# One key group moved from behind the weighted sum to in front of the next scores, in the attention stage of a fused Perceiver kernel

## The chip, the cores and the metric

The kernel runs on one core of a Trainium2 chip as a single launch. The metric is the device time of that launch in microseconds (us), as the median of several runs. A profiled execution has its own time, and a span from its first to its last instruction.

## What is computed

Six blocks follow one another on a latent array `x` of 128 rows by 256 columns. The change touches the fourth, a cross-attention of the 128 latents with a context of 12,544 rows, in which query and key go through the same linear layer and a relu, and the key is also the value:

```python
q = relu(einsum('bih,oh->bio', input, W) + b)        # 128 x 256
k = relu(einsum('bjh,oh->bjo', context, W) + b)      # 12544 x 256
scores = einsum('bid,bjd->bij', q, k)
scores = where(context_mask[:, None, :], -inf, scores)
return einsum('bij,bjd->bid', softmax(scores, axis=2), k)
```

The other blocks (an attention over the same context, a banded self-attention, two mixtures of experts and a scan) lie before and behind it and are not touched.

## The kernel before, in words

The stage is `stage_relu_context` (line 1201). The context is cut into 14 chunks of 896 rows, and each chunk has a round: round c ends chunk c (its probabilities are transposed and multiplied with the keys) and begins chunk c+1 (its scores). Products are kept exact by splitting each fp32 operand into a high part in fp32r and a low remainder, so that each product is made of three.

The keys of a chunk are computed in four groups (two halves of the 256 columns by two halves of the 896 rows, six matmuls each, `keys` on line 1477 with `relu_keys` on line 1529). Groups are numbered through, four to a chunk, 56 in all. Eighteen are done before round 0, so the keys run several chunks ahead of the scores. The table `done` (lines 1209 to 1214) spreads the other 38 over the rounds: three in rounds 0 to 9, four in rounds 10 and 11, none in rounds 12 and 13. Each group needs its chunk's context in split form: ScalarE copies the high part (`split_high`, line 1323), GpSimd subtracts to get the low one (`split_low`, line 1291). Split buffers are two deep, so a chunk can be split only when all groups of the chunk two before it are done; `first_free` (line 1216) works out in which round that holds, and `to_split` lists the chunks of each round.

Nothing is scheduled by a tool: every engine executes its own list in order, and semaphores join the lists. In round c:

- TensorE (PE) waits for the probabilities of chunk c (`dexp_done`) and for the accumulator (`du_free`). Then it transposes the keys of chunk c+1 (first half), the probabilities, and the keys (second half) (lines 1447 and 1511). One key group follows (line 1518), then `scores(c + 1)` (line 1451), whose first matmul waits until the first transposed keys have been read out of the banks that the scores will use (`dkNl_ready`), then `weighted_sum(c)` (line 1467), then the other key groups of the round (line 1525).
- ScalarE (ACT) reads out the first transposed keys (`rows_high`, line 1328), the transposed probabilities (line 1360) and the second transposed keys, applies the relu to the one key group (`keys`, line 1314), copies the high part of a context chunk if the round has one, makes the exponentials (`exp_step`, line 1333), and applies the relu to the other groups.
- VectorE (DVE) makes the low parts of what ACT read out (`rows_low`, lines 1394 and 1421), masks the scores and takes their maximum (`masked_max`, line 1397), updates the accumulator `U` after the weighted sum (line 1431), and casts the four key groups of chunk c+2 to their high part (`keys_high`, line 1374).
- GpSimd (POOL) makes the low part of a context chunk if the round has one (line 1293) and then the low parts of the four casts (`keys_low`, line 1296).
- SyncE (SP) loads context chunks and masks, each context load as soon as the split of the chunk two before it is done.

A key group alternates between PSUM banks 0 and 1, and may start when the relu of the group two before it is done.

Of the kernel before, what the change touches and what calls it, by code (L numbers as in the profile page):

```python
# [1200 lines left out]
def stage_relu_context(nc, t, sb, sem, link, ps, norms, v):  # L1201
# [3 lines left out]
    chunks = t["ctxT"].shape[0]  # L1205
    KG = 2 * KT
    FORMS = (0, 1)
    groups = KG * chunks
    early, ahead, done = 12, 15, [18]
    SKIP = 3  # L1210
    for c in range(chunks):
        left = chunks - 2 - c
        share = (groups - done[-1]) // left if left > 0 else 0
        done.append(done[-1] + share)

    def first_free(C):

        return next(c for c in range(chunks) if done[c] + 1 >= KG * (C - 1))

    to_split = {c: [C for C in range(2 + SKIP, chunks) if first_free(C) == c] for c in range(chunks)}  # L1220
    with ExitStack() as own:
        raw, cTh, cTl, kT = v["d_raw"], v["d_cTh"], v["d_cTl"], v["d_kT"]
# [26 lines left out]
        def part(x, g):  # L1249

            return x[:, g // 2, (g % 2) * HK:(g % 2 + 1) * HK]

        def turned(bank):

            return ps[:, bank:bank + 2, 0:HK].rearrange("p s (t q) -> p s t q", q=P // 2)
# [5 lines left out]
        def rows_of(x, m):  # L1261

            return by_row(x[:, :, m * P:(m + 1) * P])

        def tiles(x):

            return by_row(x[:, :].rearrange("p (t q) -> p t q", q=P))

        with nc.Block() as block:
            @block.sync  # L1270
            def _(sp):
                def load_mask(c):
                    if c >= 2:
                        sp.wait_ge(sem("dmasked"), c - 1)
                    sp.dma_start(mrow[c % 2][:, :], t["mask"][c].partition_broadcast(P)).then_inc(
                        sem(f"dmask_in{c % 2}"), 16)

                masks = 0
                for C in range(3 + SKIP, chunks):
                    split_in = next((c for c in range(chunks) if C - 2 in to_split[c]), -1)  # L1280
                    while masks <= split_in + 1:
                        load_mask(masks)
                        masks += 1
                    sp.wait_ge(sem("dcTl_ready"), C - 1 - SKIP)
                    sp.dma_start(raw[C % 2][:, :, :], t["ctxT"][C]).then_inc(sem(f"dctx_in{C % 2}"), 16)
                for c in range(masks, chunks):
                    load_mask(c)
# [24 lines left out]
            @block.scalar  # L1312
            def _(act):
                def keys(G):
                    C, g = G // KG, G % KG
                    act.wait_ge(sem("dk_done"), G + 1)
                    if C >= ring:
                        act.wait_ge(sem("dk_turned"), KT * (C - ring + 1))
                        act.wait_ge(sem("dkTl_ready"), KG * (C - ring + 1))
                    nc.scalar.activation(part(kT[C % ring], g), ps[:, G % 2, 0:HK], ACT.Relu, bias=bx[:, g // 2:g // 2 + 1],  # L1320
                                         scale=1.0).then_inc(sem("dkT_ready"), 1)

                def split_high(C):
                    act.wait_ge(sem(f"dctx_in{C % 2}"), 16 * ((C - 2) // 2 + 1))
                    act.wait_ge(sem("dk_done"), KG * (C - 1))
                    nc.scalar.copy(cTh[C % 2][:, :, :], raw[C % 2][:, :, :]).then_inc(sem("dcTh_ready"), 1)

                def rows_high(c, n):
                    act.wait_ge(sem("dk_turned"), KT * c + n + 1)
                    m = FORMS[n]  # L1330
                    nc.scalar.activation(rows_of(kNh[c % 2], m), turned(KB[m]), ACT.Copy).then_inc(sem("dkNh_ready"), 1)

                def exp_step(c):
                    b = c % 2
                    act.wait_ge(sem("dmax_done"), c + 1)
                    act.wait_ge(sem("du_free"), max(c, 1))
                    nc.scalar.activation(al[:, b:b + 1], nm[:, 1 - b:2 - b], ACT.Exp, bias=nm[:, b:b + 1], scale=-1.0)
                    nc.scalar.activation(prob[:, :, :], Sm[:, :, :], ACT.Exp, bias=nm[:, b:b + 1], scale=1.0,
                                         accum_out=rs[:, b:b + 1]).then_inc(sem("dexp_done"), 1)

                before = min(early + 2, done[0])
                for G in range(early, before):
                    keys(G)
                act.wait_ge(sem("dq_done"), 1)
                for m in range(KT):
                    nc.scalar.activation(qT[:, m, :], ps[:, 6, m * P:(m + 1) * P], ACT.Relu, bias=bx[:, m:m + 1],
                                         scale=1.0).then_inc(sem("dq_ready"), 1)
                for n in range(KT):
                    rows_high(0, n)
                for G in range(before, ahead + 1):  # L1350
                    keys(G)
                exp_step(0)
                for G in range(ahead + 1, done[0]):
                    keys(G)
                for c in range(chunks):
                    share = range(done[c], done[c + 1])
                    if c + 1 < chunks:
                        rows_high(c + 1, 0)
                    act.wait_ge(sem("dp_turned"), c + 1)
                    nc.scalar.activation(tiles(pTh), turned(4), ACT.Copy).then_inc(sem("dpTh_ready"), 1)  # L1360
                    if c + 1 < chunks:
                        rows_high(c + 1, 1)
                    for G in share[0:1]:
                        keys(G)
                    for C in to_split[c]:
                        split_high(C)
                    if c + 1 < chunks:
                        exp_step(c + 1)
                    for G in share[1:]:
                        keys(G)  # L1370

            @block.vector
# [68 lines left out]
            def _(pe):  # L1441
                def turn_keys(c, n):
                    pe.wait_ge(sem("dkT_ready"), KG * c + 2 * (n + 1))
                    m = FORMS[n]
                    for tile in range(NT):
                        for i, rows in enumerate(halves):
                            mm = nc.tensor.transpose(turned(KB[m])[:, i, tile, :],
                                                     kT[c % ring][rows, m, tile * P:(tile + 1) * P], ident[rows, rows])
                    mm.then_inc(sem("dk_turned"), 1)
# [27 lines left out]
                def keys(G):  # L1477
                    C = G // KG
                    pe.wait_ge(sem("dkT_ready"), G - 1)
                    pe.wait_ge(sem("dcTl_ready"), C + 1 - SKIP)  # L1480
                    relu_keys(nc, v, G % KG, cTh[C % 2], cTl[C % 2], ps[:, G % 2, 0:HK]).then_inc(sem("dk_done"), 1)
# [19 lines left out]
                for c in range(chunks):  # L1501
                    share = range(done[c], done[c + 1])
                    if c == chunks - 1:
                        v["spin"](5, 0)
                    pe.wait_ge(sem("dexp_done"), c + 1)
                    pe.wait_ge(sem("du_free"), c + 1)
                    if c + 1 < chunks:
                        turn_keys(c + 1, 0)
                    for tile in range(NT):
                        for i, rows in enumerate(halves):  # L1510
                            mm = nc.tensor.transpose(turned(4)[:, i, tile, :],
                                                     prob[:, :, :].rearrange("p a n -> p (a n)")[rows, tile * P:(tile + 1) * P],
                                                     ident[rows, rows])
                    mm.then_inc(sem("dp_turned"), 1)
                    if c + 1 < chunks:
                        pe.wait_ge(sem("dkNl_ready"), KT * (c + 1))
                        turn_keys(c + 1, 1)
                    for G in share[0:1]:
                        keys(G)
                    if c + 1 < chunks:  # L1520
                        scores(c + 1)
                    else:
                        v["spin"](7, 0)
                    weighted_sum(c)
                    for G in share[1:]:
                        keys(G)


# [475 lines left out]
```

## Time and profile before

| | us |
|---|---|
| runs, median of 3 | 1409.69 (1403.61 to 1410.53) |
| profiled execution, its own time | 1411.27 |
| profiled execution, span | 1409.6 |
| around the span | 1.67 |
| mean granted TensorE clock | 0.987 of full speed |
| PE busy | 1363.9 (97% of the span) |
| DVE, ACT, POOL busy | 1094.7, 855.9, 589.5 |

A timeline row gives the start (from the span's start), the time from the first to the end of the last of the merged instructions, the engine, the source line, the operation with its output and inputs, how many were merged (x), and in brackets how long the engine stood idle before, and what released it. The matmul rows overlap: the distance between the starts of two neighbouring rows is what the first one costs. The rounds of the stage run from about 1167 us (the first transposes of round 0) to about 1313 us.

### The profile page before, as it was taken

To read this page: it belongs to the slowest core of one execution; us is meant where nothing else is said; L and a number is where in the kernel's file an instruction comes from. 1 tells how busy PE (TensorE), PEld (TensorE's weight loads), DVE (VectorE), ACT (ScalarE), POOL (GpSimd) and SP (SyncE) were. 2 spreads that over 40 slices of the span, in tenths; PEclk is the share of its full clock that TensorE was granted. 3 is DMA by queue.
4 is the path that set the end of the run, shared out by engine and by line. 5 is a ranking of instruction groups with operands and counts; after the bars stand their busy time and mean duration, and the time that the engine had idled before them with its cause. 6 is when DMAs were issued, how large, how long until landed. Compare 5 with 4: busy or idle time off the path is not lost. (4 is left out here: it accounts for less than half of the span.)

```text
span 1409.6 us, 28725 instructions
## 1 busy us (share of the span) xinstructions
PE 1363.9 (97%) x11353; PEld 1195.1 (85%) x11353; DVE 1094.7 (78%) x2123; ACT 855.9 (61%) x1663; POOL 589.5 (42%) x517
## 2 busy tenths in 40 slices
PE   8999999999999999999999999999998889999888
PEld 6888888888888888888888888888886678888668
DVE  5787787877878778787787877888886539998774
ACT  4666666666666666666666666666662226665420
POOL 4353443435353535343435344443530417776030
PEclk9999999999999999999999999999999899999899
DMA  5000000000000000000000000000004511220730
GB/s 180 2 3 26 1 27 2 27 2 27 1 28 1 28 1 27 2 27 1 28 1 16 13 2 27 2 28 1 28 32 163 228 33 60 82 78 8 296 145 5
DMA packets 11259, 59.43 MB, mean 42 GB/s; under 512 B 2346, under 2 KB 4723, under 8 KB 10100
## 3 DMA queue, kind: packets, MB, share of 16 engines
q1 hardware_dynamic: 11124, 57.59, 11.1%
q8 instruction: 90, 1.47, 0.4%
q14 instruction: 45, 0.37, 0.1%
HBM read 57.45 MB, written 0.13 MB: 41 GB/s over the span
## 5 line engine op out<-in xcount | busy, mean ns | idle before, releaser
L367 POOL CAST V<-Vraw 128x512 fp32r<-128x512 f32 x189 | 115.7, 612 | 553.8 <-ACT Vraw L458 553.8
L368 POOL TENSOR_TENSOR V<-Vraw,V 128x512 fp32r<-128x512 f32 x189 | 243.9, 1291 | 15.1
L512 DVE TENSOR_REDUCE nmx<-ps 128x1 f32<-128x896 f32 x224 | 242.1, 1081 | 0.0
L669 PEld LDWEIGHTS ps<-pT,V 128*128 128x128 f32 x1568 | 215.7, 188 | 10.4 <-ACT d_kT L435 1.1
L428 ACT ACTIVATE prob<-ps,nm 128x896 f32<-128x896 f32 x224 | 223.1, 996 | 0.0
L669 PE MATMUL ps<-pT,V 128*128 128x256 f32 x1568 | 220.1, 280 | 0.7 <-ACT d_kT L435 0.7
L520 DVE TENSOR_REDUCE xn<-ps 128x128 f32<-128x256 f32 x224 | 93.8, 420 | 125.2 <-PE ps L669 125.2
L458 ACT COPY Vraw<-ps 128x512 f32<-128x512 f32 x189 | 111.0, 587 | 111.9 <-PE ps L638 111.9
L419 ACT CAST Kh<-ps 128x448 fp32r<-128x448 f32 x224 | 118.8, 531 | 71.3 <-PE ps L627 71.3
L467 ACT ACTIVATE pT<-ps 128x896 fp32r<-128x896 f32 x112 | 103.1, 921 | 93.6 <-PE ps L658 92.9
L585 DVE TENSOR_TENSOR pT<-ps,pT 128x896 fp32r<-128x896 f32 x112 | 122.3, 1092 | 38.6 <-ACT pT L467 38.6
L505 DVE TENSOR_TENSOR Kl<-ps,Kh 128x448 fp32r<-128x448 f32 x224 | 138.7, 620 | 16.0 <-ACT Kh L419 7.9
L721 PEld LDWEIGHTS ps<-ident,prob 64*128 64x128 f32 x3136 | 123.6, 138 | 26.4 <-issue 2.2
L578 DVE TENSOR_TENSOR pT<-ps,pT 128x448 fp32r<-128x448 f32 x224 | 129.3, 619 | 19.3 <-ACT pT L464 19.3
L721 PE MATMUL ps<-ident,prob 64*128 64x64 f32 x3136 | 138.8, 225 | 2.8 <-DVE xn L520 2.5
L627 PE MATMUL ps<-cTh,wkh 128*128 128x448 f32 x448 | 132.6, 377 | 7.1 <-DVE Kl L505 6.2
L464 ACT ACTIVATE pT<-ps 128x448 fp32r<-128x448 f32 x224 | 109.7, 542 | 38.5 <-PE ps L721 38.5
L638 PE MATMUL ps<-wvh,cTh 128*128 128x512 f32 x392 | 131.4, 416 | 0.4 <-DVE V L557 0.4
L627 PE MATMUL ps<-cTh,wkl 128*128 128x448 f32 x448 | 128.4, 368 | 0.5 <-DVE wkl L544 0.5
L627 PE MATMUL ps<-cTl,wkh 128*128 128x448 f32 x448 | 128.4, 368 | 0.2 <-DVE cTl L541 0.2
L638 PE MATMUL ps<-wvl,cTh 128*128 128x512 f32 x392 | 123.0, 395 | 0.0
L638 PE MATMUL ps<-wvh,cTl 128*128 128x512 f32 x392 | 122.9, 395 | 0.0
(327 smaller groups left out, 2523.6 us busy)
## 6 DMA issues: line engine op xcount, KB each, us to landing
raw<-in_ctxT SPq DMA_DIRECT2D x16, 896.0 KB, 4.5
d_raw<-in_ctxT SPq DMA_DIRECT2D x12, 896.0 KB, 4.9
w<-in_w SPq DMA_DIRECT2D x2, 4096.0 KB, 19.9
wg<-in_wg SPq DMA_DIRECT2D x1, 4352.0 KB, 18.2
wu<-in_wu SPq DMA_DIRECT2D x1, 4352.0 KB, 28.0
wd<-in_wd SPq DMA_DIRECT2D x1, 4352.0 KB, 38.0
e_ea<-in_alog SPq DMA_DIRECT2D x1, 2048.0 KB, 8.3
d_mrow<-in_mask SPq DMA_DIRECT2D x14, 112.0 KB, 4.7
```

Of the source, the lines that this page charges most:

```text
L367: link(pool, nc.gpsimd.tensor_copy(v_high(g, i), by_head(Vraw[:, j % 2, :])), "pool_chain")
L368: nc.gpsimd.tensor_tensor(v_low(g, i), by_head(Vraw[:, j % 2, :]), v_high(g, i).bitcast(F32), ALU.subtract).then_inc(sem("v_split"), 1)
L419: nc.scalar.copy(Kh[:, slot, cols], ps[:, piece_bank(p), 0:HK]).then_inc(sem("kh_ready"), 1)
L428: nc.scalar.activation(prob[u % 2][:, :, :], S[u % 2], ACT.Exp, bias=nm[:, par, h:h + 1], scale=1.0, accum_out=rs[:, b:b + 1]).then_inc(se ...
L505: nc.vector.tensor_tensor(Kl[:, slot, cols], ps[:, piece_bank(p), 0:HK], Kh[:, slot, cols].bitcast(F32), ALU.subtract).then_inc(sem("kl_re ...
L512: nc.vector.tensor_reduce(nmx[:, :], S[u % 2], mybir.AxisListType.XY, ALU.max, negate=True).then_inc(sem("chunk_max"), 1)
L578: nc.vector.tensor_tensor(pT[0][:, :, 1, rows], turned(e)[:, i, :, :], pT[0][:, :, 0, rows].bitcast(F32), ALU.subtract).then_inc(sem("pTl_ ...
L585: nc.vector.tensor_tensor(by_row(pT[1][:, :, 1, :]), turned(o), by_row(pT[1][:, :, 0, :]).bitcast(F32), ALU.subtract).then_inc(sem("pTl_re ...
L627: mm = nc.tensor.matmul(ps[:, piece_bank(p), 0:HK], w[:, k, m * P:(m + 1) * P], x[:, k, half * HK:(half + 1) * HK], start=(n == 0), stop=( ...
L638: mm = nc.tensor.matmul(ps[:, bank, :], x[:, k, i * P:(i + 1) * P], w[:, k, cols], start=(n == 0), stop=(n == 3 * KT - 1))
L669: mm = nc.tensor.matmul(sum_of(u), V[g % 2][:, k, h % HG, :], pT[u % 2][:, k, :, :].rearrange("p a q -> p (a q)"), start=(k == 0), stop=(k ...
L721: mm = nc.tensor.transpose(turned(u)[:, i, k, :], prob[u % 2][:, :, :].rearrange("p a n -> p (a n)")[rows, k * P:(k + 1) * P], ident[rows, ...
```

## The change

Two key groups instead of one stand between the transposes of a round and its scores, and what is left of the round's share (one group in rounds 0 to 9, two in rounds 10 and 11) stands behind the weighted sum. ACT's list is changed in the same way, and `first_free` counts one group more as done when the splits of a round come up.

```diff
     def first_free(C):
 
-        return next(c for c in range(chunks) if done[c] + 1 >= KG * (C - 1))
+        return next(c for c in range(chunks) if done[c] + 2 >= KG * (C - 1))
...
                     if c + 1 < chunks:
                         rows_high(c + 1, 1)
-                    for G in share[0:1]:
+                    for G in share[0:2]:
                         keys(G)
                     for C in to_split[c]:
                         split_high(C)
                     if c + 1 < chunks:
                         exp_step(c + 1)
-                    for G in share[1:]:
+                    for G in share[2:]:
                         keys(G)
...
                         turn_keys(c + 1, 1)
-                    for G in share[0:1]:
+                    for G in share[0:2]:
                         keys(G)
                     if c + 1 < chunks:
                         scores(c + 1)
                     else:
                         v["spin"](7, 0)
                     weighted_sum(c)
-                    for G in share[1:]:
+                    for G in share[2:]:
                         keys(G)
```

Worked out from `done` (18, 21, 24, ... 45, 48, 52, 56), the splits of chunks 5 to 13 stood in rounds 0, 1, 2, 3, 5, 6, 7, 9 and 10. With the change they stand in rounds 0, 0, 2, 3, 4, 6, 7, 8 and 10: those of chunks 6, 9 and 12 come a round earlier, and round 0 has two.

## Rows read from the trace of the kernel before

**Rows 1.** Waits of PE, the stage's window: who waited for whom, us in total, times, longest.

```profile
PE ps L1458 <- DVE d_kNl L1394: 2.9, 7, 1.3
```

**Rows 2.** Timeline of PE, round 3, which has no wait, and the first row of round 4.

```profile
1199.55 0.65 PE L1447 MATMUL ps<-ident,d_kT 64*128 64x64 f32 x14
...
1201.01 0.68 PE L1534 MATMUL ps<-d_cTh,d_wxh 128*128 128x448 f32 x2
...
1202.34 0.67 PE L1458 MATMUL ps<-d_kTh,d_qh 128*128 128x448 f32 x2
...
1204.88 1.00 PE L1473 MATMUL ps<-d_kNh,d_pTh 128*128 128x256 f32 x7
...
1207.39 0.57 PE L1534 MATMUL ps<-d_cTh,d_wxh 128*128 128x448 f32 x2
...
1209.92 0.65 PE L1447 MATMUL ps<-ident,d_kT 64*128 64x64 f32 x14
```

**Rows 3.** Timeline, DVE and PE, round 2: mask, casts, scores, and the next mask.

```profile
1183.95 1.09 DVE L1403 SCALAR_TENSOR_TENSOR d_Sm<-d_mrow,ps 128x896 f32<-128x896 uint8 x1 [0.67 <-issue]
...
1186.80 4.11 DVE L1379 CAST d_kTh<-d_kT 128x448 fp32r<-128x448 f32 x4
...
1191.96 0.67 PE L1458 MATMUL ps<-d_kTh,d_qh 128*128 128x448 f32 x2 [0.27 <-DVE d_kNl L1394]
...
1194.75 1.09 DVE L1403 SCALAR_TENSOR_TENSOR d_Sm<-d_mrow,ps 128x896 f32<-128x896 uint8 x1 [0.67 <-issue]
```

**Rows 4.** Timeline of PE, rounds 12 and 13: weighted sum, then the next transposes.

```profile
1302.83 0.99 PE L1473 MATMUL ps<-d_kNh,d_pTh 128*128 128x256 f32 x7
...
1306.95 0.65 PE L1511 MATMUL ps<-ident,d_prob 64*128 64x64 f32 x14 [0.33 <-ACT d_prob L1338]
```

**Rows 5.** POOL and DVE, round 2; third row: all casts of line 1379, ns min/median/max.

```profile
1183.77 4.07 POOL L1293 TENSOR_TENSOR d_cTl<-d_raw,d_cTh 128x1792 fp32r<-128x1792 f32 x1 [1.75 <-ACT d_cTh L1326]
...
1186.80 1.29 DVE L1379 CAST d_kTh<-d_kT 128x448 fp32r<-128x448 f32 x1
...
L1379 DVE CAST d_kTh<-d_kT x56: 377/1294/1353, 1152.3 to 1298.3; 128x448 fp32r<-128x448 f32 x56
...
1188.18 4.86 POOL L1298 TENSOR_TENSOR d_kTl<-d_kT,d_kTh 128x448 fp32r<-128x448 f32 x4 [0.33 <-DVE d_kTh L1379]
```

**Rows 6.** Timeline, round 0, all engines; last row: relus of key groups, stage's groups by line.

```profile
1167.16 0.65 PE L1447 MATMUL ps<-ident,d_kT 64*128 64x64 f32 x14 [0.31 <-ACT d_prob L1338]
...
1170.95 1.73 ACT L1326 CAST d_cTh<-d_raw 128x1792 fp32r<-128x1792 f32 x1
...
1172.76 4.07 POOL L1293 TENSOR_TENSOR d_cTl<-d_raw,d_cTh 128x1792 fp32r<-128x1792 f32 x1 [1.77 <-ACT d_cTh L1326]
...
1176.97 0.65 PE L1534 MATMUL ps<-d_cTh,d_wxh 128*128 128x448 f32 x2 [0.41 <-POOL d_cTl L1293]
...
1178.37 0.65 PE L1447 MATMUL ps<-ident,d_kT 64*128 64x64 f32 x14
...
L1320 ACT ACTIVATE d_kT<-ps,bx 128x448 f32<-128x448 f32 x44 | 27.7, 632 | 23.1 <-PE ps L1534 23.1
```

**Rows 7.** DMA issues of the masks: KB each, median us from issue to landing.

```profile
d_mrow<-in_mask SPq DMA_DIRECT2D x14, 112.0 KB, 4.7
```

**Rows 8.** Idle PE and its clock; third row: a window, PEclk third from the end.

```profile
1159.00 1.08 PE L1458 MATMUL ps<-d_kTh,d_qh 128*128 128x448 f32 x2 [2.63 <-issue]
...
1163.01 0.57 PE L1534 MATMUL ps<-d_cTh,d_wxh 128*128 128x448 f32 x2
...
1159.40:1160.50 1.10, 1.10 (x4) 0.97 (x4) 0.49 (x1) 0.00 (x0) 0.00 (x0) 0.50 0.00 0
...
1300.29 0.67 PE L1458 MATMUL ps<-d_kTh,d_qh 128*128 128x448 f32 x2 [1.26 <-DVE d_kNl L1394]
```

**Rows 9.** Timeline of PE: first rows of rounds 10 and 12.

```profile
1273.47 0.65 PE L1447 MATMUL ps<-ident,d_kT 64*128 64x64 f32 x14
...
1297.49 0.65 PE L1447 MATMUL ps<-ident,d_kT 64*128 64x64 f32 x14
```

## The prediction, made before the changed kernel was run

> **What bounds the kernel now.** I read the waits of PE first, then PE's timeline round by round, then what VectorE (DVE) and GpSimd (POOL) do in the same rounds. The waits show that little can be won: in the whole stage PE waited 2.9 us, seven times, for the low part of the transposed keys ahead of the scores [rows 1]. That is what the second key group is to cover. A round without this wait takes 1209.92 - 1199.55 = 10.37 us, all of it PE work [rows 2]: transposes 1.46, one group and the step to the scores 1.33, scores 2.54, weighted sum 2.51, two groups and the step to the transposes 2.53. A second group ahead of the scores costs 2.53 - 1.33 = 1.20.
>
> In a round with the wait DVE sets the pace. From the mask of one round to the scores of the next it needs 1191.96 - 1183.95 = 8.01 us, and from there to the next mask it is 2.79: a loop of 10.80 [rows 3]. The two kinds alternate: odd rounds up to 9 take 10.37 or 10.38, even ones from 2 to 8 10.80 or 10.81.
>
> Rows 4 show the second limit. Round 12 has no key groups, so that nothing but the weighted sum and a few idle-filling matmuls lies between scores and next transposes, and PE waits there for the exponentials. From the first matmul of the weighted sum to the transposes this chain (mask, maximum, exponential) takes 1306.95 - 1302.83 = 4.12 us [rows 4].
>
> **The change, part by part.** *The moved group, ahead of the scores.* PE reaches the scores 1.46 + 1.33 + 1.20 = 3.99 us after the round's start instead of 2.79. The longest wait seen in a round with a group is a few tenths, as in rows 3, so it is covered.
>
> *The moved group, behind them.* Weighted sum and one group are 2.51 + 1.33 = 3.84, under the chain of 4.12 [rows 2, 4]. So PE waits 0.28 for the exponentials, where two groups (5.04) had covered them. The round becomes 3.99 + 2.54 + 4.12 = 10.65. The old wait has gone and a new one stands behind the weighted sum. Bounds: 10.37, if the chain were a little shorter than in round 12, and 10.80, DVE's old loop. I take 10.65, because rows 4 measure the chain with ACT otherwise idle, as it will be here.
>
> *DVE's loop under it.* The four casts of the keys took 4.11 us [rows 3] because the first stood still until POOL's low part of a context chunk was done: that ran to 1183.77 + 4.07 = 1187.84, the cast from 1186.80 for 1.29, where the shortest takes 0.38; the later ones wait similarly for POOL's pieces of some 1.2 each [rows 5]. With the change ACT splits only after the second group's relu (0.63, rows 6), some 4.7 us into the round; POOL starts 1.81 later [rows 6], at 6.5. The mask falls at 3.99 + 2.79 = 6.78. So POOL starts about 0.3 ahead of the mask and holds the first cast a little under what it did in rows 3 (0.18 ahead). That puts DVE's readiness at about 7.9 us behind the mask, and PE's is 4.12 - 0.25 + 3.99 = 7.86 (0.25 is from the weighted sum's first matmul to the mask: 2.79 less the 2.54 of the scores). They meet; I add nothing, and keep 10.80 as the bound.
>
> *ACT's list.* The second relu now stands ahead of the split and the exponentials. ACT is idle for microseconds there until the maximum arrives, so it costs nothing; that cover goes only if the split ran past the mask by 2.5 us.
>
> *Round 0, where two splits meet.* This is the largest term. The groups end at 1167.16 + 3.99 = 1171.15; with the relu ACT's copy of chunk 5 starts at about 1171.8 instead of 1170.95, POOL at 1173.6, and it ends at 1177.7 [rows 6]. Group 20, now the one behind the weighted sum, is the first of chunk 5, so it waits for that: 1177.8 instead of 1176.97, and round 1 starts 1.40 later [rows 6], at 1179.2 instead of 1178.37: **+0.8**. POOL then goes straight on with chunk 6, to about 1182.0. DVE begins its casts at 1177 and gets the first one in between the two; the second stands until 1182.0, the third and fourth behind a piece of POOL each. In rows 3 and 5 the casts ended 1190.91 - 1187.84 = 3.07 after the long POOL instruction, with one cast more to do; I take 2.8, so 1184.8, and the scores 1.05 behind (1191.96 - 1190.91), at **1185.85**. PE is there at 1179.2 + 3.99 = 1183.2 and waits 2.65. Round 2 starts at 1185.85 + 2.54 + 4.12 = 1192.5; before it was 1178.37 + 10.38 = 1188.75. Lower bound of this: the casts slip through after all, and only POOL's own four pieces (1182.0 + 4.86, rows 5) hold the scores' last matmuls, some 1.3 less. Upper: 0.3 more.
>
> *The clock.* A wait of 2.63 us ahead of the first scores was followed by a granted clock of 0.50, 1.2 GHz, and those scores took 1163.01 - 1159.00 = 4.01 instead of 2.54 [rows 8]. A wait of 1.26 was not: after it the scores took 2.54 [rows 4, 8]. My 2.65 is nearest to the first, so I add 4.01 - 2.54 = 1.47; bounds 0 and 1.47. The Trainium skill (*TensorE: Matmul & The Clock Gate*, section "Why this matters for your kernels") warns only of idle gaps over about 3 us; by that rule this gap would keep the clock, and the sum would be 1413.0. The row of 2.63 disagrees with it.
>
> *Masks and loads.* SP loads the mask of chunk 2 now behind the context load that waits for the second split: issued at about 1182.4, landed 4.7 later [rows 7], 1187.1; the mask step is due at 1188.6. Hidden; if round 1 had no other wait, this would become the late one. Every other load comes no later than a round ahead of its use.
>
> *Rounds 2 to 9*: 8 x 10.65 = 85.2, so round 10 starts at 1277.7 without the clock's term, against 1273.47 [rows 9]: +4.2. (Before, rounds 0 to 9 took 106.31: 11.21, five of 10.37 or 10.38 and four of 10.80 or 10.81.) *Rounds 10 and 11* keep two groups behind the weighted sum, 5.04, which covers the chain: 3.99 + 2.54 + 5.04 = 11.57 each, 23.14 against 1297.49 - 1273.47 = 24.02 [rows 9]: -0.9. Round 12 has no groups, its wait for DVE stays. Nothing behind the stage changes.
>
> **Sum**: 4.2 - 0.9 + 1.5 = +4.8 us, on the profiled execution's 1411.27. That lies 1.58 above the median shown, 1409.69, against which I put it: **1414.5**, a third of a per cent. A measurement can tell about 0.5%, 7 us, from no change, so I expect no difference that can be told.
>
> **The rivals.** (1) *The clock holds* in round 1, as it did after 1.26: 1.5 less, 1413.0. Against it stands the row of 2.63 [rows 8]. This is also how it would go by the Trainium skill's rule in *TensorE: Matmul & The Clock Gate*. (2) *The chain is covered and the splits don't pile up*: every round to 9 costs PE's 10.37, 1167.16 + 103.7 = 1270.9 at round 10, -2.6, with rounds 10 and 11 -3.5: 1406.2. For it: DVE's wait was real and goes. Against: one group lacks 0.28 in rows 4, and POOL's two splits are in the lists. (3) *Slower*: POOL's split lies later over the casts than I reckoned. My margin is nothing: a start later by d makes the loop longer by about d/2 (the mask then moves away from it too), in the six rounds 2, 3, 4, 6, 7, 8. Added to the 4.8, d = 0.75 crosses 7 us; at d = 1.2 it is 6 x 0.6 = 3.6 more, 1418.1. For it: the second relu waits for PE, and POOL for ACT. Against: ACT has nothing else in between.
>
> **How the numbers follow.** Forecast 0.40, clock holds 0.25, (2) 0.12, (3) 0.15, the rest spread 0.08. The range of 1406 to 1418 reaches from (2) to (3), and takes in all bounds above. Faster by over 0.5% needs 1402.6, below every case: 0.03. Slower by over 0.5% needs 1416.7: most of (3) and an edge of the forecast, 0.16. The rest, 0.81, is within.
>
> **What would show it.** In the changed kernel's trace: no wait of the scores on the transposed keys in rounds 2 to 9 beyond a tenth; instead PE waits for the exponentials ahead of the transposes by some 0.3 a round; rounds of 10.65; two POOL splits back to back from about 1173.6; the second cast standing some 4 us in round 0's end; PE idle by some 2.7 ahead of round 1's scores and a clock of 0.50 behind; rounds 10 and 11 near 11.6. The prediction is wrong if rounds take 10.4 (rival 2), or if the scores still wait for DVE by half a microsecond in the rounds with a split (rival 3).

## The result, and the profile after

| | before | changed |
|---|---|---|
| median of 20 runs, us | 1405.22 | 1410.47 |
| ratio to before, 95% interval | | 1.0028 (1.0015 to 1.0042) |
| profiled execution, span, us | 1409.6 | 1406.3 |
| rounds 0 to 11 in the profile, us | 130.33 | 135.10 |

The change makes the kernel slower by 0.28%, some 3.9 us (0.0028 x 1405.22; 2.1 to 5.9 by the interval). That is little, but with 20 runs a side it is clear of noise; the two medians, 5.25 apart, lie within that interval. Two of the twelve executions of e2 below, of 2594 and 4430 us, are left out of its ratio. The two spans point the other way, because round 0 begins at 1167.16 us in the profile before and at 1159.62 in that of the changed kernel: work ahead of the stage, which the change doesn't touch, varies by more than the effect. It goes with the granted clock there, 0.91 from 1050 to 1159 us before and 0.97 from 1050 to 1152 after; and in the 35 runs of the kernel before that were taken beside e1 the time falls from 1414.18, at a mean granted clock of 0.985, to 1402.22 at 0.996. So the stage is compared from the first transposes of round 0 to those of round 12.

PE's timeline of the changed kernel (columns as before the prediction) answers to [rows 2], [rows 6] and [rows 9]. The rows are the first of round 0, the key group behind its weighted sum, the first of round 1, its scores and its weighted sum, and the first of rounds 2, 10 and 12:

```profile
1159.62 0.65 PE L1447 MATMUL ps<-ident,d_kT 64*128 64x64 f32 x14 [0.30 <-ACT d_prob L1338]
...
1170.30 0.65 PE L1534 MATMUL ps<-d_cTh,d_wxh 128*128 128x448 f32 x2 [1.58 <-POOL d_cTl L1293]
...
1171.69 0.65 PE L1447 MATMUL ps<-ident,d_kT 64*128 64x64 f32 x14
...
1178.12 0.83 PE L1458 MATMUL ps<-d_kTh,d_qh 128*128 128x448 f32 x2 [2.26 <-DVE d_kNl L1394]
...
1182.21 1.00 PE L1473 MATMUL ps<-d_kNh,d_pTh 128*128 128x256 f32 x7
...
1186.34 0.65 PE L1447 MATMUL ps<-ident,d_kT 64*128 64x64 f32 x14 [0.24 <-ACT d_prob L1338]
...
1271.74 0.65 PE L1447 MATMUL ps<-ident,d_kT 64*128 64x64 f32 x14 [0.23 <-ACT d_prob L1338]
...
1294.72 0.65 PE L1447 MATMUL ps<-ident,d_kT 64*128 64x64 f32 x14
```

Read the idle times in brackets. In round 0 the group behind the weighted sum waits 1.58 us for POOL's low part of chunk 5. In round 1 the scores wait 2.26 for DVE, and then take 1182.21 - 1178.12 = 4.09 instead of 2.54. Rounds 2 to 10 each open with 0.23 or 0.24 of waiting for the exponentials. PE's waits in the stage, which answer to [rows 1], sum that up (us in total, times, longest):

```profile
PE ps L1458 <- DVE d_kNl L1394: 3.5, 2, 2.3
...
PE ps L1447 <- ACT d_prob L1338: 2.4, 10, 0.3
PE ps L1534 <- POOL d_cTl L1293: 1.6, 1, 1.6
```

The scores' wait for the transposed keys, seven times before, is down to two, the 2.26 of round 1 and the 1.26 of round 12 that stands in [rows 8]. In place of the others stand ten waits for the exponentials; only one of them, round 0's 0.30, was there before.

Why round 1 waits is seen on POOL and DVE in round 0 of the changed kernel (the last row is all casts of line 1379, ns min/median/max); it answers to [rows 5]:

```profile
1166.11 8.21 POOL L1293 TENSOR_TENSOR d_cTl<-d_raw,d_cTh 128x1792 fp32r<-128x1792 f32 x2 [2.65 <-ACT d_cTh L1326]
...
1169.16 7.91 DVE L1379 CAST d_kTh<-d_kT 128x448 fp32r<-128x448 f32 x4
...
1170.33 4.24 DVE L1379 CAST d_kTh<-d_kT 128x448 fp32r<-128x448 f32 x1
...
1174.26 4.89 POOL L1298 TENSOR_TENSOR d_kTl<-d_kT,d_kTh 128x448 fp32r<-128x448 f32 x4
...
1176.99 1.08 DVE L1394 TENSOR_TENSOR d_kNl<-ps,d_kNh 128x896 fp32r<-128x896 f32 x1
...
L1379 DVE CAST d_kTh<-d_kT x56: 380/1272/4239, 1146.3 to 1295.5; 128x448 fp32r<-128x448 f32 x56
```

POOL makes both low parts back to back until 1174.3. The second cast, which takes 0.38 us at its shortest, takes 4.24: it stands for as long as the second low part runs. All four take 7.91 instead of some 4, and what DVE has behind them in its list, the low part of the transposed keys that round 1's scores wait for, starts only at 1176.99.

The clock behind the wait of 2.26 (a window of the scores, PEclk third from the end), against the third row of [rows 8]:

```profile
1179.00:1180.00 1.00, 1.00 (x4) 0.87 (x4) 1.00 (x3) 0.00 (x0) 0.16 (x1) 0.50 0.28 94
```

It fell to 0.50, 1.2 GHz, as the row of 2.63 had suggested.

By rounds, in us (predicted: from the prediction's own starts of rounds, the clock's 1.47 put into round 1):

| | before | predicted | changed |
|---|---|---|---|
| round 0 | 11.21 | 12.0 | 12.07 |
| round 1 | 10.37 | 14.8 | 14.65 |
| rounds 2 to 9 | 84.73 | 85.2 | 85.40 |
| rounds 10 and 11 | 24.02 | 23.1 | 22.98 |
| together | 130.33 | 135.2 | 135.10 |

### The profile page after: what moved, and what is told of

The parts are those of the page before. It is cut to its first block and busy times, and to the rows that moved or that the text cites. A ratio compares the mean times of both kernels' runs of the same rounds, so it can differ in the third digit from the quotient of the medians.

```text
span 1406.3 us, 28725 instructions
## 1 busy us (share of the span) xinstructions
PE 1357.6 (97%) x11353; PEld 1191.1 (85%) x11353; DVE 1097.4 (78%) x2123; ACT 856.4 (61%) x1663; POOL 589.4 (42%) x517
## 3 DMA queue, kind: packets, MB, share of 16 engines
q8 instruction: 90, 1.47, 0.4%
```

## The experiments

Theory A is the prediction's: most of the loss is the meeting of two splits in round 0, the move itself costs a little, and rounds 10 and 11 gain. Theory B puts the loss on the new wait for the exponentials, once a round. All lengths below are those of rounds 0 to 11 of the run's own profile, from the first row of round 0 to that of round 12; ratios are to the kernel before, with their 95% intervals.

| run | first rows of rounds 0 and 12 | rounds 0 to 11, us | ratio to before |
|---|---|---|---|
| before | 1167.16, 1297.49 | 130.33 | |
| changed | 1159.62, 1294.72 | 135.10 | 1.0028 (1.0015 to 1.0042) |
| e1: splits in their old rounds | 1161.41, 1292.79 | 131.38 | 0.9990 (0.9974 to 1.0005) |
| e2: POOL's pieces between the splits | 1161.82, 1300.63 | 138.81 | 1.0038 (1.0019 to 1.0058) |
| e8: as e2, masks loaded earlier | 1166.23, 1297.30 | 131.07 | 1.0013 (0.9995 to 1.0031) |
| e4: move in rounds 1 to 9 alone | 1161.54, 1293.33 | 131.79 | 1.0004 (0.9987 to 1.0022) |
| e5: small matmuls in round 1's gap | 1160.93, 1295.62 | 134.69 | 1.0029 (1.0012 to 1.0046) |
| e3: move in rounds 10, 11 alone | 1165.48, 1294.85 | 129.37 | 1.0004 (0.9986 to 1.0023) |
| e6: ACT copies the chunk first | 1163.46, 1291.09 | 127.63 | 0.9985 (0.9971 to 0.9999) |
| e7: e6 and e3 | 1159.38, 1286.52 | 127.14 | 0.9969 (0.9954 to 0.9983) |
| e9: e1, ACT copies first | 1162.76, 1291.55 | 128.79 | one profile, not timed |
| r1: changed, again | 1167.03, 1302.18 | 135.15 | one profile, not timed |
| r2: changed, again | 1161.08, 1296.18 | 135.10 | one profile, not timed |

### e1: the splits left in their old rounds

The changed kernel with the old test for splits:

```diff
-        return next(c for c in range(chunks) if done[c] + 2 >= KG * (C - 1))
+        return next(c for c in range(chunks) if done[c] + 1 >= KG * (C - 1))
```

> The changed kernel with the splits left in their old rounds (round 0 has one split, not two). Theory A (the two splits of round 0 hold the casts of VectorE, and with them round 1's scores): round 1 falls from 14.65 to 10.7 us, no wait of some 2 us ahead of its scores, clock stays; rounds 0 to 11 together 131.2 us against 135.1 in the changed kernel and 130.3 before; time +0.9 us on before, ratio 1.0006. Theory B (the new wait for the exponentials, once a round, is the cost): hardly anything changes, rounds 0 to 11 stay at 134 or more, ratio 1.003.

PE's timeline of e1, first rows of rounds 0, 1, 2 and 12, and its casts in round 0:

```profile
1161.41 0.65 PE L1447 MATMUL ps<-ident,d_kT 64*128 64x64 f32 x14 [0.30 <-ACT d_prob L1338]
...
1173.47 0.65 PE L1447 MATMUL ps<-ident,d_kT 64*128 64x64 f32 x14
...
1184.06 0.65 PE L1447 MATMUL ps<-ident,d_kT 64*128 64x64 f32 x14 [0.24 <-ACT d_prob L1338]
...
1292.79 0.65 PE L1447 MATMUL ps<-ident,d_kT 64*128 64x64 f32 x14
```

```profile
1170.95 4.06 DVE L1379 CAST d_kTh<-d_kT 128x448 fp32r<-128x448 f32 x4
```

The casts are back to 4.06, round 1 to 1184.06 - 1173.47 = 10.59, and the stage to 131.38: 3.72 of the 4.77 us have gone with one number. The move itself is still in place, with its wait of 0.24 a round, but rounds 1 to 9 together are only 0.98 longer than before (96.08 against 95.10). So theory B falls as the main cause. The time was a little better than expected: 1.0006 lies just outside the interval, whose upper end is 1.0005, while the stage says 1.05 us slower than before. Single runs scatter by up to 12 us, along with their granted clock, so I trust the stage for differences of this size; the time doesn't confirm them.

### e2 and e8: POOL's order in round 0

The changed kernel, POOL's list, in e2:

```diff
-                    for C in to_split[c]:
+                    for C in to_split[c][:1]:
                         split_low(C)
                     if c + 2 < chunks:
                         for g in range(KG):
                             keys_low(c + 2, g)
+                    for C in to_split[c][1:]:
+                        split_low(C)
```

> The changed kernel with both splits still in round 0, but GpSimd makes the low parts of the four casts between them, so that the second split doesn't stand ahead of them. Theory A: the casts take about 4 us instead of 7.9, round 1 falls from 14.65 to about 10.7, rounds 0 to 11 are 131.2 us, ratio 1.0006, as with the old splits. If a second split as such is the cost (ScalarE's copy, its load), it stays near 134, ratio 1.003.

DVE's timeline of e2, the casts of round 0 and the mask step of round 1, and POOL's second low part of a chunk:

```profile
1171.36 4.07 DVE L1381 CAST d_kTh<-d_kT 128x448 fp32r<-128x448 f32 x4
...
1186.60 1.09 DVE L1405 SCALAR_TENSOR_TENSOR d_Sm<-d_mrow,ps 128x896 f32<-128x896 uint8 x1 [7.80 <-DMA d_mrow<-in_mask]
...
1177.52 4.05 POOL L1293 TENSOR_TENSOR d_cTl<-d_raw,d_cTh 128x1792 fp32r<-128x1792 f32 x1
```

The casts did come down to 4.07, so the half of the expectation that tests the hold came out. The total didn't: 138.81 us and a ratio of 1.0038 lie above both of the outcomes that were expected. A mask that had been hidden is now late, and DVE stands 7.80 us for it. SP loads the mask of chunk 2 behind a context load that waits for the second split, and this edit moved that split's end back to 1177.52 + 4.05 = 1181.57, 19.75 us into the stage instead of 14.70. The granted clock was 0.50 again behind that wait (1188 to 1194 us), and round 2 took 12.38. The prediction had named this mask as what would be late next. e8, on top of e2, loads each mask one step earlier:

```diff
-                    while masks <= split_in + 1:
+                    while masks <= split_in + 2:
```

> e2_pool_order with each mask loaded one step earlier in SyncE's list, ahead of the context load that waits for the second split. Theory A: with the casts free and the mask there, round 1 takes 10.7 us, rounds 0 to 11 together 131.3 against 137 or more in e2_pool_order and 135.1 in the changed kernel; ratio 1.0005. If the two splits in one round cost something beyond the casts and the mask, 133 or more.

It has two splits in round 0 and takes 131.07 us (1297.30 - 1166.23), the same as e1 within about 0.3; its casts in round 0 take 4.07, and no mask is late. So two splits in a round cost nothing that shows by themselves. What costs is where the second one stands: on POOL, ahead of the four pieces; in SP's list, with the load that waits for it ahead of a mask.

### e4: the move alone, in rounds 1 to 9

The kernel before, in ACT's list and in PE's:

```diff
-                    for G in share[0:1]:
+                    for G in share[0:(2 if 1 <= c <= 9 else 1)]:
...
-                    for G in share[1:]:
+                    for G in share[(2 if 1 <= c <= 9 else 1):]:
```

> The kernel before with two groups ahead of the scores in rounds 1 to 9 alone; rounds 0, 10 and 11 and the splits as before. It prices the moved group by itself. Theory A: rounds 1 to 9 take 10.57 to 10.78 us each, 96.0 together against 95.1, so rounds 0 to 11 131.2 us, ratio 1.0006. Theory B (the wait for the exponentials is the cost): some 3 us and more, rounds 0 to 11 at 133.5, ratio 1.0025.

PE's timeline of e4, first rows of rounds 1 and 10, round 10's scores, first row of round 11:

```profile
1172.72 0.65 PE L1447 MATMUL ps<-ident,d_kT 64*128 64x64 f32 x14
...
1268.81 0.65 PE L1447 MATMUL ps<-ident,d_kT 64*128 64x64 f32 x14 [0.23 <-ACT d_prob L1338]
...
1272.93 0.67 PE L1458 MATMUL ps<-d_kTh,d_qh 128*128 128x448 f32 x2 [1.17 <-DVE d_kNl L1394]
...
1281.73 0.65 PE L1447 MATMUL ps<-ident,d_kT 64*128 64x64 f32 x14
```

Rounds 1 to 9 take 1268.81 - 1172.72 = 96.09, as expected, against 95.10 before. The length of rounds 0 to 11 is 0.6 over what was expected because of round 10, which takes 12.92 instead of 12.03: it has one group ahead of the scores again and begins as early after the mask as the rounds before it, so the scores wait 1.17 for what DVE does behind its casts. I read this as: a round that starts as soon as the exponentials are there needs the second group, so that it costs something to move the group in one round and not in the next.

### e5: no idle PE ahead of round 1's scores

The changed kernel, PE's list, ahead of the scores:

```diff
+                    if c == 1:
+                        pe.wait_ge(sem("dkT_ready"), done[1] + 1)
+                        for _ in range(16):
+                            nc.tensor.matmul(ps[:, 1, HK:512], ident[:, :], ident[:, 0:512 - HK], start=True, stop=True)
```

> The changed kernel with 16 small matmuls (of the unit matrix, results unused) in the gap ahead of round 1's scores, so that TensorE isn't idle there. Theory A with the clock as a term of its own: the granted clock stays at 1.00, these scores take 2.54 us instead of 4.09, rounds 0 to 11 fall by 1.5 to 133.6, ratio 1.0020. If the clock is the whole cost, it falls to about 131 and the ratio to 1.0005; if the slow scores came from something other than the clock, nothing changes.

PE's timeline of e5, the small matmuls, the scores, the weighted sum; and a window of the scores:

```profile
1177.02 3.68 PE L1523 MATMUL ps<-ident 128*128 128x64 f32 x32
...
1180.51 0.64 PE L1458 MATMUL ps<-d_kTh,d_qh 128*128 128x448 f32 x2
...
1183.02 0.99 PE L1473 MATMUL ps<-d_kNh,d_pTh 128*128 128x256 f32 x7
```

```profile
1182.00:1183.00 1.00, 1.00 (x6) 0.93 (x5) 0.00 (x0) 0.00 (x0) 0.00 (x0) 1.00 0.00 0
```

The clock stays at 1.00 and the scores take 2.51 us instead of 4.09, so the slow scores were the clock. The length of rounds 0 to 11 fell by only 0.4, not by 1.5, and the ratio, 1.0029, not at all: the 16 matmuls stand as 32 records and took 3.49 us to the scores, longer than the gap of 2.26. The scores began 19.58 us into the stage instead of 18.50, so 1.08 of the gain was spent on the filling. The clock is a term of its own of 1.5 us, not the whole cost.

### r1 and r2: does the clock always fall there?

> The changed kernel once more, for a second profile: does the clock fall again behind the wait of some 2.3 us ahead of round 1's scores? Behind the wait of 2.63 ahead of round 0's scores, the same in every kernel here, it fell in 3 of 10 profiles. If the fall is a matter of the execution, rounds 0 to 11 are 135.1 us where it falls and 133.6 where it doesn't; if it belongs to this wait, 135.1 each time.

> As r1_changed_again, a third profile of the changed kernel: 135.1 us for rounds 0 to 11 where the clock falls, 133.6 where it doesn't.

Both took 135.1, with waits of 2.25 and 2.24 us. The granted clock was 0.50 behind both. So it fell in three profiles of three, and the case of 133.6 didn't occur.

### e3, e6, e7 and e9: what the move is worth, and what is better

e3 is the kernel before, edited in ACT's list and in PE's:

```diff
-                    for G in share[0:1]:
+                    for G in share[0:(2 if c >= 10 else 1)]:
...
-                    for G in share[1:]:
+                    for G in share[(2 if c >= 10 else 1):]:
```

> The kernel before with two groups ahead of the scores and two behind in rounds 10 and 11 alone, the rounds with four groups. Theory A: there two groups still cover the exponentials, so the moved group takes the wait for VectorE away and gives nothing back: 11.5 us each instead of 12.0, rounds 0 to 11 129.4 against 130.3, ratio 0.9993. If the move costs a wait wherever it is made, no gain.

Rounds 0 to 11 were 129.37, as expected; rounds 10 and 11 took 1294.85 - 1271.84 = 23.01 together against 24.02 before [rows 9]. A gain of 1 us doesn't show in the time, whose interval reaches 0.18% or 0.19%, some 2.6 us, to either side.

e6 is the kernel before with two steps of ACT's list exchanged:

```diff
-                    for G in share[0:1]:
-                        keys(G)
                     for C in to_split[c]:
                         split_high(C)
+                    for G in share[0:1]:
+                        keys(G)
```

> The kernel before, with nothing changed but ScalarE's list: the copy of a context chunk ahead of the relu of the round's first group. GpSimd's long instruction then starts and ends some 0.5 us sooner and holds VectorE's first cast less. Theory A (the old wait of the scores comes from that hold): rounds 2, 4, 6 and 8 fall from 10.81 to about 10.4, round 0 by 0.4, rounds 0 to 11 to 128.3, ratio 0.9985. If the wait comes from VectorE's own work, rounds 2, 4, 6 and 8 stay at 10.8 and the time doesn't change.

POOL, DVE and PE of e6 in round 2 (its first row, and that of round 3), to set beside [rows 3] and [rows 5]:

```profile
1189.40 4.06 POOL L1293 TENSOR_TENSOR d_cTl<-d_raw,d_cTh 128x1792 fp32r<-128x1792 f32 x1 [1.09 <-ACT d_cTh L1326]
...
1190.10 1.09 DVE L1403 SCALAR_TENSOR_TENSOR d_Sm<-d_mrow,ps 128x896 f32<-128x896 uint8 x1 [0.67 <-issue]
...
1192.96 3.58 DVE L1379 CAST d_kTh<-d_kT 128x448 fp32r<-128x448 f32 x4
...
1184.53 0.65 PE L1447 MATMUL ps<-ident,d_kT 64*128 64x64 f32 x14
...
1194.89 0.65 PE L1447 MATMUL ps<-ident,d_kT 64*128 64x64 f32 x14
```

POOL's long instruction now starts 0.70 us ahead of the mask step instead of 0.18, so the casts take 3.58 instead of 4.11, and round 2 takes 10.36 instead of 10.81. All of the old wait in rounds 0 to 10 is gone, without moving a key group. The stage is 2.7 us shorter, 0.7 more than the expected 2.0, mainly because round 10, which I hadn't counted, lost its wait too (0.44).

> The edits of e6_split_first and e3_last_rounds together. Theory A: both gains add up, rounds 0 to 11 127.4 us against 130.3, ratio 0.9979, faster than both kernels; under the other reading of either, no more than one of the two gains.

Both edits together give 127.14 us (1286.52 - 1159.38) and a ratio of 0.9969 (0.9954 to 0.9983): faster than before, and so than the changed kernel. The gains of 2.70 and 0.96 come to 3.19 together and not to 3.66, because both edits take away the same wait in round 10. This is the version to keep.

e9 is e1 with both relus behind the copy of the chunk in ACT's list, so that nothing holds DVE:

```diff
-                    for G in share[0:2]:
-                        keys(G)
                     for C in to_split[c]:
                         split_high(C)
+                    for G in share[0:2]:
+                        keys(G)
```

> The changed kernel with the splits in their old rounds, and ScalarE's copy of a context chunk ahead of the relus of both groups: the move alone, with VectorE's hold gone as in e6_split_first. Theory A: what is left is the wait for the exponentials, so every round from 1 to 9 takes 10.57 us, 0.2 over the 10.37 to 10.40 of e6_split_first; rounds 0 to 11 about 130 us against 127.1 in e7_split_first_last_rounds, which differs by the place of the group in rounds 0 to 9 alone. If the second group ahead of the scores were worth something by itself, it is at or under 127.1.

PE's timeline of e9, first rows of rounds 1, 3, 4 and 10:

```profile
1173.43 0.65 PE L1447 MATMUL ps<-ident,d_kT 64*128 64x64 f32 x14
...
1194.59 0.65 PE L1447 MATMUL ps<-ident,d_kT 64*128 64x64 f32 x14 [0.24 <-ACT d_prob L1338]
...
1205.14 0.65 PE L1447 MATMUL ps<-ident,d_kT 64*128 64x64 f32 x14 [0.23 <-ACT d_prob L1338]
...
1268.57 0.65 PE L1447 MATMUL ps<-ident,d_kT 64*128 64x64 f32 x14 [0.24 <-ACT d_prob L1338]
```

Rounds 1 to 9 take 95.14, or 10.57 each, against 93.41 in e6, which differs by the place of one group. That is the price of the move in a round with three groups: 0.19 us, nine times. The casts take 3.18 or 3.19 in these rounds, and the wait of 0.23 or 0.24 for the exponentials is the only one that the trace shows for PE there. (The total of 128.79 is 1.2 under what was expected, since round 0 fell to 10.67.)

## Why the prediction was right or wrong

**What bounds the kernel**, DVE's loop of 10.80 against PE's 10.37: right. e6 shortens the loop alone and the rounds fall to PE's work.

**The moved group behind the scores**: right. A wait for the exponentials has taken the place of the old one. It is 0.24 instead of 0.28; rounds are 10.56 to 10.59 or 10.75 to 10.79, where I had 10.65 for all. The longer ones are those ahead of which the four casts took 4.05 to 4.10 (3.19 to 3.87 ahead of the others), so that DVE's loop still decides: the margin that I put at nothing went against me in every other round. That is rival 3 in small, 0.2 over eight rounds, not the 3.6 that it was priced at.

**Round 0**: right, in place, cause and size: 12.07 against 12.0. **Round 1**: the four casts ended 17.45 us behind the start of round 0, where I had 17.6, and the scores' wait was 2.26 for my 2.65. e1 and e8 show that the order of the two splits is its cause.

**The clock**: the value taken, 1.47, measured 1.55, and the bound of 0 didn't occur in three profiles. What I rested it on was weaker than I knew: behind the same wait of 2.63 us ahead of round 0's scores the clock fell in only 3 of the 13 profiles of this case (those of before, e3 and e8, where these scores took 4.01 or 4.02), the one that I had read among them. So the value came out, but the ground for it was in part luck. The Trainium skill (*TensorE: Matmul & The Clock Gate*, "Why this matters for your kernels") warns of gaps over about 3 us; here the clock fell behind 2.24 to 2.26 us in three profiles of three, so the measurement disagrees with that figure.

**Masks**: right as a warning; e2 made the mask late by 7.80.

**Rounds 10 and 11**: -0.9 predicted, -1.04 measured.

**Where it was wrong.** The steps gave +4.8 us and the stage shows +4.77, which is nearer than the terms deserve: rounds 2 to 9 cost 0.2 more than forecast, and rounds 1, 10 and 11 together 0.3 less. What failed is the last step, "A measurement can tell about 0.5%, 7 us, from no change, so I expect no difference that can be told." The prediction gives no reason for that bound; it is as wide as the spread of the three runs that it had (6.92 us). Twenty runs a side resolve 0.13% or 0.14%, and both the third of a per cent that my own sum had forecast as a loss and the 0.28% measured are clear of it: I should have called it slower. The figure of 1414.5 also missed the measured 1410.47 by 4, and that is the base: 1409.69 was the median of three runs that scattered by 7 us, while twenty gave 1405.22. The term itself, 4.8, lies inside the measured 2.1 to 5.9.

## What to carry to other kernels

When a group of work is moved to cover one wait, price what it had covered where it stood: here 0.44 us in every other round were traded for some 0.2 in each, and 0.4 in some. A constant that moves work between steps may also pile two pieces into one step; look at the table that it makes, not at the line. And ask who holds the late engine: swapping two lines in ScalarE's list removed the wait that the move of a key group only exchanged.

## What the runs showed of the hardware that was not expected

A DVE cast stood still for a whole GpSimd instruction of 4.2 us, eleven times its shortest (4.24 against 0.38), although the two work on different tiles; before, the longest had been 1.35. The first cast, which had stood since 1169.16, was done at about the time GpSimd passed from its first instruction to its second (1170.1); the second cast starts at 1170.33, 0.2 later, and stood through GpSimd's second instruction. In e9, where GpSimd's instruction is done before the casts begin (1167.83 + 4.06 against 1172.30 in round 0), all four took 3.20. The clock's fall behind one and the same PE wait of 2.63 us came in 3 of 13 profiles, and behind 2.24 to 2.26 us in 3 of 3; what decides between them stays open.
